# Gathering expert slot tiles by token number instead of scattering tokens into slots

## The chip, the cores and the metric

The kernel runs on one core of a Trainium2 chip. Five engines work side by side: TensorE (PE in the profile; PEld is its weight load), VectorE (DVE), ScalarE (ACT), GpSimd (POOL) and SyncE (SP). In this kernel SP issues the plain DMAs and POOL the indirect ones, whose row numbers come out of a tile in SBUF. Engines wait for one another through semaphores. The metric is the device time of one launch in microseconds (us), the median over runs.

## The reference

Two layers over 2048 tokens of width 128. The first is a top-k attention with 16 heads. The second is an ordinary attention followed by a mixture of experts, and only the end of that is touched here:

```
def _moe_mlp(x, gate_w, gate_b, w1, w2):          # x: 2048 tokens x 128, E = 8 experts, hidden 512
    logits = xf @ gate_w + gate_b
    one_hot = jax.nn.one_hot(jnp.argmax(logits, axis=-1), E, dtype=xf.dtype)
    h = jax.nn.gelu(jnp.einsum('td,edh->teh', xf, w1), approximate=True)
    y = jnp.einsum('teh,ehd->ted', h, w2)
    out = jnp.einsum('te,ted->td', one_hot, y)
...
x = x + _moe_mlp(_layernorm(x, ln2_w, ln2_b), gate_w, gate_b, w1, w2)
```

So each token goes to the one expert with the highest gate score, through two matrices with a gelu between, and the result is added to the token.

## The kernel before

The program is five instruction streams, written by hand, one for each engine; nothing reorders them. `attention(0)` and `attention(1)` take most of the time. The last 100 us are the expert stage.

Tokens lie in `xy`, 128 partitions x 16 tiles x (residual x, normalised y). When the attention is done, `router_input` normalises the last four tiles, PE turns them and computes the gate scores (`gate_scores`, L960), and DVE finds the one-hot expert of each token (`oh`) and prefix sums over the tiles (L1492 to L1504). Three matmuls (L1024 to L1027) sum them over the partitions: tokens in each expert, and each token's rank in its expert. DVE then computes how many tiles of 128 slots each expert takes, the first tile of each expert (`first_of`, L1519) and each token's place among 24 x 128 slots (`place_f`, `place_i`, L1521 to L1526). An expert's last tile may be part empty.

Then the tokens are moved, in POOL's queue order:

- L622, 16 indirect DMAs: tile by tile, the 1 KB rows (x, y) of `xy` are scattered to their places in the DRAM tensor `sorted_tokens`.
- SP waits for all 16 and loads the sorted rows back in 8 DMAs (L546): the y halves into `xs`, the x halves into `ys`, both in the SBUF tensor that held the keys (`KA` in the profile).
- L626, 16 more indirect DMAs scatter the token numbers to `slot_tokens`; the row numbers for them are computed by DVE at L1555 to L1563. SP loads them back with L548. An empty slot keeps the number 2^20.
- L631, 24 indirect DMAs, one for each slot tile: the tile's results are scattered to the rows of `out` that the token numbers name. Each waits for its tile (`s_ys`), the first also for the token numbers (`s_slot`). Numbers past 2047 write nothing.

Both DRAM tensors are filled ahead by SP (L534, L537), zeros and 2^20.

The expert loop runs over the 24 tiles. PE transposes tile j + 2 (L1037), runs the four matmuls of the first layer of tile j + 1 (L1045) and the four of the second layer of tile j (L1055). Each float32 matmul shows as two instructions. ACT scales the transposed tile (L696) and takes the gelu (L706). DVE copies the expert's weights out of `MT` into double buffers (L1540, L1547; the expert's number is read into a register first) and adds the result to the residual (L1570). All tiles of routing numbers lie in the SBUF tensor that the profile calls `Mq`.

Of the kernel before, what the change touches and what calls it, by code (L numbers as in the profile page):

```python
# [5 lines left out]
F32 = mybir.dt.float32  # L6
# [6 lines left out]
P = 128  # L13
S = 2048
# [40 lines left out]
LOADS = 4  # L55
TPL = SLOT_TILES // LOADS
# [51 lines left out]
def build(nc, in_, out):  # L108
    ctx = ExitStack()
    with ctx:  # L110
# [6 lines left out]
        def sem(name):  # L117
            return ctx.enter_context(nc.semaphore(name))
# [83 lines left out]
        xs = over_keys(SLOT_TILES * D).rearrange("p (j d) -> p j d", d=D)  # L202
        ys = over_keys(SLOT_TILES * D).rearrange("p (j d) -> p j d", d=D)
# [14 lines left out]
        zeros = over_masks(D)  # L218
# [10 lines left out]
        begun_by = sums.rearrange("p a n -> p (a n)").rearrange("p (t j) -> p t j", t=TILES)  # L229
# [10 lines left out]
        place_f = over_masks(TILES)  # L240
        place_i = over_masks(TILES).bitcast(I32)
        row_f = over_masks(TILES)
        row_i = over_masks(TILES).bitcast(I32)
        nobody = over_masks(SLOT_TILES).bitcast(I32)
        token = over_masks(TILES).bitcast(I32)
        slot_token = over_masks(SLOT_TILES).bitcast(I32)
# [23 lines left out]
        xs_rows = nc.dram_tensor("sorted_tokens", [SLOT_TILES * P, 2 * D], F32).ap()  # L270
        slot_rows = nc.dram_tensor("slot_tokens", [SLOT_TILES * P, 1], I32).ap()
# [4 lines left out]
        s_moe_w = sem("expert_weights_loaded_and_slots_cleared")  # L276
# [58 lines left out]
        s_place = sem("one_hot_then_places_ready")  # L335
        s_scat = sem("tokens_scattered")
# [8 lines left out]
        s_ids = sem("token_numbers_scattered")  # L345
        s_xr = [sem(f"residuals_loaded{i}") for i in range(LOADS)]
        s_slot = sem("slot_tokens_loaded")
# [37 lines left out]
        def _(sp):  # L385
# [146 lines left out]
            sp.wait_ge(s_id0, 7)  # L532
            for a in range(2):
                sp.dma_start(xs_rows.rearrange("(j p) (a d) -> p j a d", p=P, a=2)[:, :, a, :],  # L534
                             zeros[:, :].unsqueeze(1).to_broadcast([P, SLOT_TILES, D])).then_inc(s_moe_w, 16)
            sp.wait_ge(s_rc, 9)
            sp.dma_start(slot_rows.rearrange("(p j) o -> p (j o)", p=P), nobody[:, :]).then_inc(s_moe_w, 16)  # L537
# [3 lines left out]
            sp.wait_ge(s_scat, 16 * TILES)  # L541
            slots = xs_rows.rearrange("(j p) (a d) -> p j a d", p=P, a=2)
            for a, dst, done in ((1, xs, s_x), (0, ys, s_xr)):
                for i in range(LOADS):
                    js = slice(i * TPL, (i + 1) * TPL)
# [7 lines left out]
        def _(pool):  # L553
# [42 lines left out]
            nc.gpsimd.memset(zeros[:, :], 0.0).then_inc(s_id0, 1)  # L596
# [9 lines left out]
            pool.wait_ge(s_id0, 7)  # L606
# [7 lines left out]
            nc.gpsimd.iota(nobody[:, :], pattern=[[0, SLOT_TILES]], base=1 << 20, channel_multiplier=0).then_inc(s_rc, 1)  # L614
            nc.gpsimd.iota(token[:, :], pattern=[[P, TILES]], base=0, channel_multiplier=1).then_inc(s_rc, 1)
# [3 lines left out]
            pool.wait_ge(s_place, 2)  # L619
            pool.wait_ge(s_moe_w, 32 * E + 48)  # L620
            for t in range(TILES):
                nc.gpsimd.indirect_dma_start(xs_rows, bass.IndirectOffsetOnAxis(place_i[:, t:t + 1], 0),  # L622
                                             xy[:, t, :, :].rearrange("p a d -> p (a d)"), None).then_inc(s_scat, 16)
            pool.wait_ge(s_place, 3)
            for t in range(TILES):
                nc.gpsimd.indirect_dma_start(slot_rows, bass.IndirectOffsetOnAxis(row_i[:, t:t + 1], 0),  # L626
                                             token[:, t:t + 1], None).then_inc(s_ids, 16)
            pool.wait_ge(s_slot, 16)
            for j in range(SLOT_TILES):
                pool.wait_ge(s_ys, j + 1)  # L630
                nc.gpsimd.indirect_dma_start(out.rearrange("b s d -> (b s) d"),  # L631
                                             bass.IndirectOffsetOnAxis(slot_token[:, j:j + 1], 0), ys[:, j, :], None,
                                             bounds_check=S - 1, oob_is_err=False).then_inc(s_out, 16)
# [76 lines left out]
        def _(pe):  # L710
# [312 lines left out]
            pe.wait_ge(s_rc, 7)  # L1023
# [6 lines left out]


            def transpose_slots(j):
                if j % TPL == 0:
                    pe.wait_ge(s_x[j // TPL], 32)
# [36 lines left out]
        def _(dve):  # L1071
# [329 lines left out]
            def attention(a):  # L1401
                for G in range(GROUPS * a, GROUPS * (a + 1)):
# [161 lines left out]
            for j in range(SLOT_TILES):  # L1564
# [3 lines left out]
                if j % TPL == 0:  # L1568
                    dve.wait_ge(s_xr[j // TPL], 16)
# [36 lines left out]
```

## Time and profile before

| | us |
|---|---|
| median of 3 runs | 1389.76 (1387.97 to 1390.29) |
| the profiled execution, its own time | 1392.31 |
| its span, first to last instruction | 1390.6 |
| last matmul of the attention ends | about 1280 |
| routing, to the first indirect DMA | 1308.7 |
| first transpose of a slot tile | 1334.7 |
| last result added by DVE | 1383.6 |
| last indirect DMA issued | 1384.7 |

Times inside an execution count from its first instruction. Durations in the text come from this one execution. "Idle before" in a row is the time that the engine stood still before the instruction, and the name after the arrow is what it waited for; "issue" there means that it waited for nothing that the profile shows. The granted clock (PEclk) is 1.00 at 2.4 GHz and 0.50 at 1.2 GHz.

### The profile page before, as it was taken

How to read it: one execution, taken by the hardware profiler on the slowest of the kernel's cores; microseconds unless marked ns; L12 is line 12 of the kernel's file. 1: busy time of each engine (PE TensorE's matmuls, PEld its weight loads, DVE VectorE, ACT ScalarE, POOL GpSimd, SP SyncE). 2: the span in 40 equal slices, each digit the busy share in tenths (PEclk: the TensorE clock that was granted, in tenths of full speed). 3: DMA queues.
4: the chain of work that ended last, by engine and by line, in shares of the span. 5: the costliest groups of instructions: out<-in, count | busy, mean ns of one | idle time of the engine just before them, and what ended most of it. 6: DMA issues, size and time to landing. Idle time of an engine off the chain costs nothing.

```text
span 1390.6 us, 27573 instructions
## 1 busy us (share of the span) xinstructions
PE 1188.4 (85%) x11383; PEld 330.9 (24%) x11384; DVE 505.3 (36%) x2077; ACT 1022.7 (74%) x968; POOL 81.9 (6%) x94
## 2 busy tenths in 40 slices
PE   4842699999999999999967499999999999998257
PEld 2310122222222222222224111121112112211157
DVE  5899288517860687020027400010001003100424
ACT  2300588888889888999944099999999998997034
POOL 2100000000000000010000000000000001000366
PEclk9955699999999999999978689999999999999579
DMA  2742101101120012000004490000000000000040
GB/s 72 208 76 42 29 17 32 29 15 17 29 32 15 17 29 32 15 2 2 2 1 143 107 271 13 1 13 1 13 13 1 13 1 13 1 0 1 34 120 30
DMA packets 85076, 52.34 MB, mean 38 GB/s; under 512 B 42878, under 2 KB 81600, under 8 KB 84934
## 3 DMA queue, kind: packets, MB, share of 16 engines
q1 hardware_dynamic: 82886, 47.24, 14.9%
q0 software_dynamic: 2048, 3.16, 0.7%
q8 instruction: 95, 1.56, 0.5%
q14 instruction: 47, 0.39, 0.1%
HBM read 22.11 MB, written 19.81 MB: 30 GB/s over the span
## 4 chain that ended last, share of the span: by engine, by line
PE 61%; issue 17%; DVE 11%; ACT 7%; POOL 2%; DMA 2%; SPq 0%; POOLq 0%; DVEq 0%; ACTq 0%
PE Po L887 25%; PE SX L864 16%; ACT Pb L684 7%; PE SX L873 7%; PE Po L789 3%; DVE cand L1280 3%; PE SX L1045 2%; PE Po L1055 1%; PE Po L899 1%; PE SX L772 1%; POOL sorted_tokens L622 1%; DVE sw L1266 1%; DVE cand L1289 1%; DVE top L1288 1%; DVE Mq L1293 1%
## 5 line engine op out<-in xcount | busy, mean ns | idle before, releaser
L684 ACT ACTIVATE Pb<-SX 128x1024 f32<-128x1024 f32 (+1 forms) x854 | 959.3, 1206 | 215.2 <-PE SX L873 158.8
L887 PE MATMUL Po<-Pb,VA 128*9 128x512 f32 x4096 | 538.9, 598 | 6.6 <-DVE OT L1380 4.7
L864 PE MATMUL SX<-QA,KA 51*128 51x512 bf16 x2048 | 406.5, 388 | 35.5 <-ACT Pb L684 21.4
L1380 DVE COPY OT<-Po 128x512 f32<-128x512 f32 x32 | 22.1, 692 | 583.6 <-PE Po L887 550.2
L864 PEld LDWEIGHTS SX<-QA,KA 51*128 51x128 bf16 x2048 | 94.5, 93 | 518.6 <-ACT Pb L684 427.2
L1280 DVE MAX8 cand<-sw 128x8 f32<-128x32 f32 x1024 | 122.7, 198 | 2.2
L873 PE MATMUL SX<-MT,masking 32*32 32x512 bf16 x4096 | 112.5, 388 | 0.6 <-issue 0.6
L887 PEld LDWEIGHTS Po<-Pb,VA 128*9 128x9 f32 x4096 | 61.4, 88 | 173.2 <-issue 161.9
L578 POOL TENSOR_TENSOR rs<-ve,mhalf 128x12 f32<-128x12 f32 (+2 forms) x7 | 14.6, 2084 | 1200.4 <-DVE ve L1102 1200.4
L696 ACT ACTIVATE attT<-SX,colb 128x128 f32<-128x128 f32 x24 | 10.9, 457 | 64.9 <-PE SX L1037 64.9
L1266 DVE SCALAR_TENSOR_TENSOR sw<-Po,xy 128x512 f32<-128x512 f32 x48 | 33.2, 692 | 66.2 <-PE Po L789 63.0
L789 PE MATMUL Po<-kiT,qiT 64*128 64x512 f32 x96 | 53.9, 641 | 0.0
L873 PEld LDWEIGHTS SX<-MT,masking 32*32 32x32 bf16 x4096 | 35.3, 88 | 74.7 <-issue 74.7
L789 PE MATMUL SX<-kiT,qiT 64*128 64x512 f32 x32 | 27.6, 971 | 25.7 <-DVE sw L1266 25.2
L1288 DVE MAX8 top<-cand 128x8 f32<-128x64 f32 (+3 forms) x112 | 36.7, 328 | 3.7
L1293 DVE TENSOR_SCALAR_CACHE_REDUCE Mq<-sw,top 128x2048 bf16<-128x2048 f32 x16 | 37.5, 2346 | 0.6
L1289 DVE MATCH_REPLACE8 cand<-top,cand 128x64 f32<-128x64 f32 (+3 forms) x112 | 34.7, 310 | 0.0
L1037 PE MATMUL SX<-ident,KA 128*128 128x128 f32 x24 | 6.8, 294 | 28.8 <-DMA KA<-sorted_tokens 28.8
L718 PE MATMUL SX<-ident,att 128*128 128x128 f32 x32 | 6.0, 318 | 27.5 <-DVE att L1156 18.1
L899 PE MATMUL Po<-ident,OT 128*128 128x128 f32 x128 | 22.0, 298 | 6.9 <-DVE att L1386 5.3
L1045 PE MATMUL SX<-attT,KA 128*128 128x128 f32 x192 | 27.2, 288 | 0.3 <-ACT attT L696 0.3
L1385 DVE RECIPROCAL rec<-Po 128x16 f32<-128x16 f32 x32 | 8.2, 258 | 51.3 <-PE Po L899 51.3
(182 smaller groups left out, 628.8 us busy)
## 6 DMA issues: line engine op xcount, KB each, us to landing
KA<-k_rows SPq DMA_DIRECT2D x16, 384.0 KB, 11.7
QA<-q_rows SPq DMA_DIRECT2D x32, 192.0 KB
k_rows<-Ks SPq DMA_DIRECT2D x40, 128.0 KB, 1.8
q_rows<-Qs SPq DMA_DIRECT2D x40, 128.0 KB, 1.8
MT<-in_w SPq DMA_DIRECT2D x16, 256.0 KB, 6.9
sorted_tokens<-Mq SPq DMA_DIRECT2D x2, 1536.0 KB, 11.6
KA<-sorted_tokens SPq DMA_DIRECT2D x8, 384.0 KB, 6.4
xy<-in_x SPq DMA_DIRECT2D x4, 256.0 KB, 3.8
```

Of the source, the lines that this page charges most:

```text
L684: nc.scalar.activation(Pb[:, u % WRING:u % WRING + w, :], SX[:, u % RING:u % RING + w, :], ACT.Exp).then_inc(s_exp, 1)
L789: mm(index_bank(t, c)[:, 0:CHUNK], qiT[:, t * P:(t + 1) * P], kiT[:, c * CHUNK:(c + 1) * CHUNK], start=True, stop=True).then_inc(s_idx_ps, 1)
L864: last = mm(SX[:, u % RING, :], KA[rows, j, kt * P:(kt + 1) * P], QA[rows, j, :], start=True, stop=a == 1, skip_group_check=True)
L873: last = mm(SX[KEY_BLOCK * b:KEY_BLOCK * (b + 1), (4 * m + R) % RING, :], masking[rows, rows], MT[rows, g % 2, BLOCKS * g4 + b, :], start= ...
L887: last = mm(Po[32 * R:32 * R + VW, 0, :], VA[:, BLOCKS * g4 + rr, 4 * hq + R, :], Pb[:, (4 * m + R) % WRING, :], start=(r == 0), stop=(r = ...
L899: last = nc.tensor.transpose(Mi[:, i * P:(i + 1) * P], OT[:, i // 2, i % 2, tt * P:(tt + 1) * P], ident[:, :])
L1045: last = mm(Sp[:, j % 2, c * P:(c + 1) * P], w1s[:, j % 2, c * P:(c + 1) * P], xsT[:, j % 2, :], start=True, stop=True)
L1266: return v.scalar_tensor_tensor(out=sw[:, cols].rearrange("p (b n) -> p b n", n=P), in0=bank[:, 0:CHUNK].rearrange("p (b n) -> p b n", n=P ...
L1280: last = v.max(cand[:, 8 * at:8 * at + 8], sw[:, c * CHUNK + n:(c + 1) * CHUNK:CHUNK_STRIPES])
L1288: link(v.max(top8[:, :], best))
L1289: link(v.match_replace(best, top8[:, :], best, TAKEN))
L1293: link(v.tensor_scalar(Mq[:, t % 2, :], sw[:, :], top8[:, 7:8], None, ALU.is_lt, ALU.add, accum_out=masked_keys[:, t:t + 1]))
```

## The change

No token is scattered into slots any more. SP stores `xy` to a DRAM tensor `token_rows` in token order, four stores of 512 KB, each when its four tiles are normalised. POOL gathers each slot tile with one indirect DMA (24 of them) straight into `slots`, an SBUF tile that holds x and y of a slot side by side, so `ys` and `xs` are its two halves. Four semaphores take turns: gather j waits until gather j - 4 has landed. PE waits for each tile's own gather instead of for a quarter of the slots.

The token numbers of the slots are computed on the chip. DVE builds for each tile of tokens a one-hot 128 x 128 of the row that each token has in its slot tile (`in_row`, 16 of them in two instructions), and a 128 x 24 that has the token's number plus one in the column of its slot tile (`in_tile`). Sixteen accumulated matmuls multiply them; the sum at (row, tile) is the number plus one, zero in an empty slot. DVE turns that into `slot_source` (empty: row 0) for the gathers and `slot_target` (empty: about 2^20) for the scatters of the results. The clearing of the DRAM tensors, the number scatters and both loads back are gone.

```
+            for t in range(TILES):                                      # PE
+                if t % (TILES // 2) == 0:
+                    pe.wait_ge(s_place, 2 + 2 * t // TILES)
+                last = mm(Sp[:, 2, 0:SLOT_TILES], in_row[:, t, :], in_tile[:, t, :], start=(t == 0), stop=(t == TILES - 1))
+            last.then_inc(s_map, 1)
...
-            sp.wait_ge(s_scat, 16 * TILES)                              # SP
-            for a, dst, done in ((1, xs, s_x), (0, ys, s_xr)):
-                for i in range(LOADS):
-                    sp.dma_start(dst[:, js, :], slots[:, js, a, :]).then_inc(done[i], 16)
-            sp.wait_ge(s_ids, 16 * TILES)
-            sp.dma_start(slot_token[:, :], slot_rows.rearrange("(p j) o -> p (j o)", p=P)).then_inc(s_slot, 16)
+            for g in range(GROUPS):
+                sp.wait_ge(s_xg, 2 * GROUPS + g + 1)
+                sp.dma_start(token_rows...[:, g * TPG:(g + 1) * TPG, :], xy[:, g * TPG:(g + 1) * TPG, :, :]...).then_inc(s_rows, 16)
...
-            pool.wait_ge(s_place, 2)                                    # POOL
-            for t in range(TILES):
-                nc.gpsimd.indirect_dma_start(xs_rows, ...place_i[:, t:t + 1]..., xy[:, t, :, :]..., None).then_inc(s_scat, 16)
-            pool.wait_ge(s_place, 3)
-            for t in range(TILES):
-                nc.gpsimd.indirect_dma_start(slot_rows, ...row_i[:, t:t + 1]..., token[:, t:t + 1], None).then_inc(s_ids, 16)
-            pool.wait_ge(s_slot, 16)
+            pool.wait_ge(s_rows, 16 * GROUPS)
+            pool.wait_ge(s_qk, 2 * LUNITS)
+            pool.wait_ge(s_index, 1)
+            for j in range(SLOT_TILES):
+                if j >= GATHERS:
+                    pool.wait_ge(s_gat[j % GATHERS], 16 * (j // GATHERS))
+                nc.gpsimd.indirect_dma_start(slots[:, j, :], None, token_rows, ...slot_source[:, j:j + 1]...
+                                             ).then_inc(s_gat[j % GATHERS], 16)
+            pool.wait_ge(s_index, 2)
```

The end of POOL's queue before, from the first indirect DMA on (the names in square brackets are semaphores; a number behind x counts equal rows):

```order
L622 DMA sorted_tokens<-xy,Mq 3072x256 [waits expert_weights_loaded_and_slots_cleared,one_hot_then_places_ready]
L622 DMA sorted_tokens<-xy,Mq 3072x256 x15
L626 DMA slot_tokens<-Mq 3072x1 [waits one_hot_then_places_ready]
L626 DMA slot_tokens<-Mq 3072x1 x15
L631 DMA out<-KA,Mq 2048x128 [waits expert_output_copied,slot_tokens_loaded]
L631 DMA out<-KA,Mq 2048x128 [waits expert_output_copied] x23
```

And the end of POOL's queue of the changed kernel, from the gathers on; `KA<-token_rows` is a gather:

```order
L619 DMA KA<-token_rows,Mq 128x256 x24
L625 DMA out<-KA,Mq 2048x128 x24
L109 UNCONDITIONAL_BRANCH
```

So 56 indirect DMAs become 48, and the 24 that write results still stand behind all others in one queue. On DVE, before, from `first_of` (L1519) to the places as integers (`place_i`, L1526); `vector_chain` is DVE waiting for its own last instruction:

```order
L1519 TENSOR_REDUCE Mq<-Mq 128x8 [waits vector_chain]
L1521 SCALAR_TENSOR_TENSOR Mq<-Mq,SX 128x128 [waits vector_chain]
L1524 TENSOR_TENSOR Mq<-Mq 128x128 [waits vector_chain]
L1525 TENSOR_REDUCE Mq<-Mq 128x16 [waits vector_chain]
L1526 CAST Mq<-Mq 128x16 [waits vector_chain]
```

On DVE of the changed kernel, from `first_of` (L1518) to the two instructions that build `in_row` (the shape is that of the result):

```order
L1518 TENSOR_REDUCE Mq<-Mq 128x8 [waits vector_chain]
L1521 TENSOR_TENSOR Mq<-SX,Mq 128x128 [waits vector_chain]
L1522 TENSOR_REDUCE Mq<-Mq 128x16 [waits vector_chain]
L1523 TENSOR_TENSOR Pb<-Mq 128x256 [waits vector_chain]
L1525 TENSOR_REDUCE Mq<-Pb 128x16 [waits vector_chain]
L1526 SCALAR_TENSOR_TENSOR Mq<-Mq 128x16 [waits vector_chain]
L1528 TENSOR_TENSOR Mq<-Mq 128x128 [waits vector_chain]
L1530 TENSOR_REDUCE Mq<-Mq 128x16 [waits vector_chain]
L1531 SCALAR_TENSOR_TENSOR Mq<-Mq 128x16 [waits vector_chain]
L1533 TENSOR_TENSOR Pb<-Mq 128x384 [waits vector_chain]
L1535 TENSOR_TENSOR Pb<-Pb,Mq 128x384 [waits vector_chain]
L1539 TENSOR_TENSOR Pb<-Mq 128x1024 [waits vector_chain]
```

Four instructions stood between `first_of` and POOL's first indirect DMA; now eleven stand ahead of PE's sixteen matmuls, and one more (L1552, `slot_source`) behind them. The conversions of small integer tiles (L1488, L1489 before) now run at the start of the last group of attention.

## Rows read from the trace of the kernel before

**Rows 1.** Chain that ended last, late part: start us, us, what.

```profile
1308.69 1.21 POOL sorted_tokens L622
...
1328.01 2.40 DMA sorted_tokens<-xy,Mq
1330.43 4.21 DMA KA<-sorted_tokens
1334.69 0.49 PE SX L1037
```

**Rows 2.** Timeline of POOL (start us, us, engine line op, [idle before <- releaser]).

```profile
1308.69 1.21 POOL L622 DMA_INDIRECT sorted_tokens<-xy,Mq  x1 [14.22 <-DVE Mq L1526]
...
1329.28 0.96 POOL L626 DMA_INDIRECT slot_tokens<-Mq  x1 [0.30 <-issue]
1330.54 0.95 POOL L626 DMA_INDIRECT slot_tokens<-Mq  x1 [0.31 <-issue]
...
1348.34 0.95 POOL L626 DMA_INDIRECT slot_tokens<-Mq  x1 [0.30 <-issue]
1353.13 1.17 POOL L631 DMA_INDIRECT out<-KA,Mq  x1 [3.84 <-DVE KA L1570]
1354.61 0.99 POOL L631 DMA_INDIRECT out<-KA,Mq  x1 [0.30 <-DVE KA L1570]
1355.90 0.98 POOL L631 DMA_INDIRECT out<-KA,Mq  x1 [0.30 <-issue]
...
1371.35 1.20 POOL L631 DMA_INDIRECT out<-KA,Mq  x1 [0.30 <-issue]
1372.86 0.98 POOL L631 DMA_INDIRECT out<-KA,Mq  x1 [0.30 <-issue]
...
1384.71 0.98 POOL L631 DMA_INDIRECT out<-KA,Mq  x1 [0.30 <-issue]
```

**Rows 3.** Timeline of DVE, routing; the same columns, with operands and shapes.

```profile
1300.86 0.17 DVE L1489 TENSOR_SCALAR Mq<-Mq 128x24 f32<-128x24 int32 x1
...
1307.25 0.29 DVE L1521 SCALAR_TENSOR_TENSOR Mq<-Mq,SX 128x128 f32<-128x128 f32 x1
1307.57 0.29 DVE L1524 TENSOR_TENSOR Mq<-Mq 128x128 f32<-128x128 f32 x1
...
1308.21 0.17 DVE L1526 CAST Mq<-Mq 128x16 int32<-128x16 f32 x1
...
1308.49 0.36 DVE L1529 TENSOR_TENSOR Mq<-Mq 128x192 f32<-128x192 f32 x1
...
1312.17 0.56 DVE L1556 TENSOR_TENSOR Mq<-Mq 128x384 f32<-128x384 f32 x1
```

**Rows 4.** Timeline of PE and PEld in the same columns: gate scores, first expert tiles.

```profile
1298.76 1.78 PEld L960 LDWEIGHTS Po<-gw,xT 128*128 128x128 f32 x8 [1.31 <-DVE xT L1145]
...
1335.71 2.07 PE L1045 MATMUL SX<-attT,KA 128*128 128x128 f32 x8 [0.34 <-ACT attT L696]
...
1337.79 1.91 PE L1045 MATMUL SX<-attT,KA 128*128 128x128 f32 x8
...
1340.55 0.97 PEld L1045 LDWEIGHTS SX<-attT,KA 128*128 128x128 f32 x8
```

**Rows 5.** Stretches: us, busy (x) of PE, PEld, DVE, ACT, POOL; PEclk, DMA share, GB/s.

```profile
1298.00:1301.00 3.00, 1.88 (x8) 1.78 (x8) 1.03 (x4) 0.00 (x0) 0.00 (x0) 0.50 0.00 0
...
1339.00:1340.00 1.00, 1.00 (x8) 1.00 (x7) 0.00 (x0) 0.26 (x1) 0.70 (x2) 0.59 1.20 290
...
820.00:830.00 10.00, 9.76 (x70) 1.48 (x69) 0.00 (x0) 10.00 (x8) 0.00 (x0) 1.00 1.12 338
```

**Rows 6.** DMA issues of the page: queue, op xcount, KB each, median us to landing.

```profile
KA<-sorted_tokens SPq DMA_DIRECT2D x8, 384.0 KB, 6.4
```

**Rows 7.** Timeline of DVE in the expert loop, a copy beside POOL, and the end.

```profile
1369.39 0.63 DVE L1547 COPY KA<-MT 128x512 f32 x1
...
1383.30 0.29 DVE L1570 TENSOR_TENSOR KA<-KA,Po 128x128 f32<-128x128 f32 x1 [0.67 <-PE Po L1055]
```

**Rows 8.** Timeline of SP's queue from 1170 us on: its first row.

```profile
1330.43 8.38 SPq L546 DMA_DIRECT2D KA<-sorted_tokens  x8
```

More of the change, by code:

```diff
@@ L239, in build @@
         expert_i = over_masks(SLOT_TILES).bitcast(I32)
-        place_f = over_masks(TILES)
-        place_i = over_masks(TILES).bitcast(I32)
+        rank_f = over_masks(TILES)
+        tile_f = over_masks(TILES)
         row_f = over_masks(TILES)
[L243 to L246, printed above, removed]
+        number = over_masks(TILES)
+        lane = over_masks(P)
+        filled = over_masks(SLOT_TILES)
+        slot_source = over_masks(SLOT_TILES).bitcast(I32)
+        slot_target = over_masks(SLOT_TILES).bitcast(I32)
+        pbflat = Pb[:, :, :].rearrange("p a n -> p (a n)")
+        in_row = pbflat[:, 4 * QG:4 * QG + TILES * P].rearrange("p (t r) -> p t r", t=TILES)
+        in_tile = pbflat[:, 8 * QG:8 * QG + TILES * SLOT_TILES].rearrange("p (t j) -> p t j", t=TILES)
+        passed = pbflat[:, 9 * QG:9 * QG + TILES * TILES].rearrange("p (t k) -> p t k", t=TILES)
         qm = attT[:, :].bitcast(BF16)[:, 0:2 * P].rearrange("p (a n) -> p a n", a=2)
@@ L344, in build @@
         s_ys = sem("expert_output_copied")
-        s_ids = sem("token_numbers_scattered")
-        s_xr = [sem(f"residuals_loaded{i}") for i in range(LOADS)]
-        s_slot = sem("slot_tokens_loaded")
+        s_gat = [sem(f"slot_tile_gathered{i}") for i in range(GATHERS)]
+        s_map = sem("slot_numbers_summed")
+        s_index = sem("slot_sources_then_targets_ready")
         s_out = sem("results_scattered")
@@ L631, in _ @@
                 nc.gpsimd.indirect_dma_start(out.rearrange("b s d -> (b s) d"),
[L632 removed]
+                                             bass.IndirectOffsetOnAxis(slot_target[:, j:j + 1], 0), ys[:, j, :], None,
                                              bounds_check=S - 1, oob_is_err=False).then_inc(s_out, 16)
@@ L1029, in _ @@
                skip_group_check=True).then_inc(s_rank_ps, 1)
+            for t in range(TILES):
+                if t % (TILES // 2) == 0:
+                    pe.wait_ge(s_place, 2 + 2 * t // TILES)
+                last = mm(Sp[:, 2, 0:SLOT_TILES], in_row[:, t, :], in_tile[:, t, :], start=(t == 0),
+                          stop=(t == TILES - 1), skip_group_check=True)
+            last.then_inc(s_map, 1)
             def transpose_slots(j):
-                if j % TPL == 0:
-                    pe.wait_ge(s_x[j // TPL], 32)
+                pe.wait_ge(s_gat[j % GATHERS], 16 * (j // GATHERS + 1))
                 if j >= 2:
@@ L1420, in attention @@
                             router_input(5, 0, EARLY)
+                            dve.wait_ge(s_rc, 9)
+                            for numbers in (full, slot, number, lane):
+                                last = v.tensor_scalar(numbers[:, :], numbers[:, :].bitcast(I32), 1.0, None, ALU.mult)
+                            link(last)
                     for s in range(GSTEPS):
@@ new lines, in _ @@
+            link(v.tensor_tensor(in_tile, tile_f[:, :].unsqueeze(2).to_broadcast([P, TILES, SLOT_TILES]),
+                                 slot[:, :].unsqueeze(1).to_broadcast([P, TILES, SLOT_TILES]), ALU.is_equal))
+            link(v.tensor_tensor(in_tile, in_tile, number[:, :].unsqueeze(2).to_broadcast([P, TILES, SLOT_TILES]),
+                                 ALU.mult))
+            for half in range(2):
+                ts = slice(half * TILES // 2, (half + 1) * TILES // 2)
+                v.tensor_tensor(in_row[:, ts], row_f[:, ts].unsqueeze(2).to_broadcast([P, TILES // 2, P]),
+                                lane[:, :].unsqueeze(1).to_broadcast([P, TILES // 2, P]), ALU.is_equal
+                                ).then_inc(s_place, 1)
```

88 lines of the change are left out of this document (39 added, 49 removed).

## The prediction

> **What bounds the kernel now.** I read the page first: PE is busy for 85% of the span, ACT for 74%, but that is the attention, which the change leaves alone. All edits lie behind the attention's end near 1280 us or under its cover, so the question is which chain of work sets the end from 1300 us on. The chain of waits names it: POOL's 16 token scatters from 1308.69, the last one's landing (2.40 us), SP's load back (4.21), then PE's expert loop from 1334.69 [rows 1] until DVE's last addition, started at 1383.30 [rows 7]. The second thing to read is POOL's own timeline, because all indirect DMAs stand in its queue [rows 2]. It issues one about every 1.265 us (1330.54 less 1329.28: 0.96 of work, 0.30 between two), in the result scatters one every 1.29. Its 32 first DMAs last until 1349.3; it stands 3.84 us for the numbers to come back; its 24 scatters take 1353.13 to 1384.71. So in the kernel before two chains end almost together: PE's loop (results at 1383.6) and POOL's queue (last issue 1384.71). The span ends 5.9 us behind that last issue, and I leave that as it is. Shortening one chain alone brings little: the sum must be made on both.
>
> **The routing gets longer.** L1488 and L1489 leave the path; DVE's start on the scores moves up by about 0.17 us (1300.86 + 0.17 is just ahead of L1492) [rows 3], so `first_of` is followed at 1307.08 instead of 1307.25. From there eleven instructions, priced by shape from [rows 3], with 0.03 between dependent ones: 128 columns cost 0.29, 192 cost 0.36, 384 cost 0.56, 16 cost 0.17. That is 0.157 + n/960, which gives 0.42 for 256 and 1.22 for 1024 columns. Four of 128 columns (L1521, L1522, L1528, L1530): 1.28. Two of 256 (L1523, L1525): 0.90. Two of 16 (L1526, L1531): 0.40. Two of 384 (L1533, L1535): 1.18. Half of `in_row` (L1539): 1.22. Sum 4.98, so PE may start at 1312.1. The second half of `in_row` is ready at 1313.2, while PE still works on the first eight matmuls, so it costs nothing.
>
> **PE's sixteen matmuls** are 32 instructions, each with its load of 128 weight columns, and 24 moving columns. The nearest rows are the gate scores, 8 columns, clock 0.50: 1.78 us for 8, so 0.222 each [rows 4, 5]. At full clock the loop's row is 0.97 for 8, so 0.12 [rows 4]. The bounds are 32 x 0.222 = 7.1 and 32 x 0.12 = 3.8 us. PE has rested since 1305.9, so it starts at 0.50. In the expert loop it came from rest, worked unbroken from 1335.71, and the level rose within 1339 to 1340 [rows 5], behind 8 + 1 + 8 instructions and one or two more [rows 4]. I take 18 at 0.222 and 14 at 0.12: 5.7 us. The sum is ready at 1317.8. L1552 and POOL's start behind it: L1526 started at 1308.21 and POOL at 1308.69 [rows 2, 3], 0.48. **First gather: 1318.3, that is 9.6 us later than the first scatter before.**
>
> **POOL's queue.** What an indirect DMA that gathers costs to issue no row shows. Scatters of 1 KB rows and of 4-byte rows both take 0.96, those of 512 bytes 0.98, the longest 1.21 [rows 2]. The issue does not depend on the bytes, so I take 0.96 for a gather too; the bounds are 0.85 (an estimate, as far below as half the extra of the longer rows is above) and 1.21. The 16 token scatters took 1308.69 to 1329.28, 16 x 1.265 + 0.35, so 24 gathers take 30.7 us. The 32 issues that they replace lasted from 1308.69 to about 1349.6 (1348.34 + 1.265), 40.9: **10.2 us less**. The stand for the numbers, 1349.6 to 1353.13, goes: `slot_target` is ready before 1319. **3.5 less**. The 23 intervals between result scatters took 31.6; some waited for DVE at the end. With no wait they are 21 x 1.29 plus two longer ones (1.48 at 1353.13, 1.51 at 1371.35): 30.0 to 30.1. **1.6 less.** POOL's sum: +9.6 - 10.2 - 3.5 - 1.6 = **-5.7 us**. In places: gathers 1318.3 to 1349.0, last scatter issued 1379.0, span end 1384.9.
>
> **PE's chain is then no longer late.** Gather 0 lands about 2.4 us behind its issue (the scatter's landing, [rows 1]), near 1321; PE transposes tile 1 near 1322.3 and begins the first layer at 1322.5, where it was 1335.71: 13.2 us earlier. A tile takes PE 1.9 us and a gather comes every 1.27, so later tiles are there in time. The last addition would start at 1370.1, nearly 9 us ahead of POOL's last scatter. That is what the queue's order does: the scatter of tile 0, ready at 1328, waits behind 24 gathers until 1349. The big gain of the chain that the profile shows as last goes into waiting results.
>
> **What costs nothing.** SP's three early stores fall near 1183; SP issues nothing from 1170 to 1330 [rows 8]. The fourth is released near 1296.5 and is 512 KB; by the load's 6.4 us for 384 KB [rows 6] it lands by 1305, 13 us ahead of need. Beyond that cover each us would delay every gather by one. The clearing stores moved 338 GB/s at 820 to 830 while ACT was busy 10.00 of 10 us [rows 5]: nothing gained. Four small conversions fall where DVE is idle. DVE's weight copies for tiles 0 and 1 now start near 1319.5 and are done by 1321.5, just ahead of PE; 1 us late would still fall into PE's 9 us of slack.
>
> **Rivals.** (1) *The gather's issue is dearer.* At 1.21 instead of 0.96 for each of 24: +6.0, 1390.1, no change. For it: nothing but the occasional long row. Chance 0.07. (2) *Landing paces the gathers*, the one that ends slower. Gather j waits for j - 4; four issues are 5.06 us. At the scatter's 2.4 us there is room; at the 6.4 us of loads from DRAM [rows 6] each of the five rounds behind the first lasts 6.7 instead of 5.06: +8.2, 1392.3. It turns slower than before from a landing of 5.9 us. Against it: those loads went out together, 8 deep; a gather is 128 KB. Chance 0.05. (3) *VectorE's copies stop POOL.* In the loop DVE copies 512 columns twice in 1.9 us (0.43 each), 32 copies during the gathers. If each held an issue for its length for the 76% of time in which POOL issues: +10.5, 1394.6. Against it: number scatters beside these copies took 0.95 like those ahead of them [rows 2]; it is the copy that once took 0.63 [rows 7]. Chance 0.03. (4) *The queue doesn't bind*: if gathers issued much faster, PE's chain would end it, at most 13 us earlier, 1376.6; all 24 gathers would have to take 22 us. Chance 0.03.
>
> The Trainium skill (SBUF — State Buffer, "Who interferes with whom") says that a VectorE copy in a two-port mode and GpSimd's writing of descriptors shut each other out, the later one waiting. That is rival 3; by the rows the trace shows the wait on VectorE's side only. The Trainium skill (DMA: Bandwidth & Descriptors, "Anatomy of one DMA") gives 2.0 us plus bytes over 436 GB/s for a GpSimd DMA, by which a gather of 128 KB would land in 2.3 us, an estimate; it speaks against rival 2 and agrees with the scatter's 2.40.
>
> **The numbers.** Forecast, chance 0.82: 5.7 us less. The profiled execution took 1392.31 and would take 1386.6; its offset to the median (1389.76) stays, so 1384.1. Its own range: the matmuls at either clock are -1.9 or +1.4, an issue of 0.85 would be -2.6, medians of few runs scatter by 1: 1382 to 1387. For 8 in 10 I take 1381.5 to 1388, with some of rival 1. A measurement of this kernel can tell about 0.2% (2.8 us) from no change. Faster by more: 0.82 (the forecast but for 0.03 of it, and rival 4). Within: 0.10. Slower: 0.08.
>
> **What would show it.** Right: first gather near 1318, gathers every 1.27 us, no wait between them, first result scatter near 1349 and 24 without an idle gap, PE's last matmul about 9 us ahead of the last scatter, the chain of waits through POOL. Wrong: gather rows over 1.0 us or with a releaser "DMA", PE idle in the loop for a gather, sixteen matmuls outside 3.8 to 7.1 us, or results ready behind POOL.

## The result and the profile after

| | before | changed |
|---|---|---|
| median over 8 runs each | 1390.25 (1387.97 to 1391.53) | 1385.70 (1383.49 to 1387.00) |
| ratio, 95% interval | | 0.9966 (0.9956 to 0.9977) |
| the profiled execution, its own time | 1392.31 | 1386.98 |
| its span | 1390.6 | 1385.3 |

The changed kernel is faster by 4.6 us, a third of a per cent, with an interval of 3.2 to 6.1 us (what the ratio's bounds take off 1390.25). The prediction said 1384.1, in a range of 1381.5 to 1388.0.

The end of the attention falls at slightly different times in two executions, so places are best counted from one instruction just ahead of the routing: POOL's last square-root guess. Before, it starts at:

```profile
1293.09 1.38 POOL L578 TENSOR_TENSOR rs<-ve,mhalf 128x4 f32<-128x4 f32 x1 [114.26 <-DVE ve L1102]
```

The timeline of POOL in the changed kernel (start us, us, engine line op, in brackets the idle time before and its releaser), from that instruction to the last issue:

```profile
1292.51 1.38 POOL L571 TENSOR_TENSOR rs<-ve,mhalf 128x4 f32<-128x4 f32 x1 [114.36 <-DVE ve L1101]
1319.86 1.17 POOL L619 DMA_INDIRECT KA<-token_rows,Mq  x1 [25.96 <-DVE Mq L1556]
...
1349.09 0.94 POOL L619 DMA_INDIRECT KA<-token_rows,Mq  x1 [0.30 <-DVE KA L1582]
1350.34 1.02 POOL L625 DMA_INDIRECT out<-KA,Mq  x1 [0.30 <-issue]
...
1380.05 0.98 POOL L625 DMA_INDIRECT out<-KA,Mq  x1 [0.30 <-issue]
```

24 gathers last 1350.34 - 1319.86 = 30.5 us, the 23 intervals between result scatters 29.7. Between any two of the 48 stand 0.30 us and no more; in [rows 2] there was a stand of 3.84. POOL's queue is one unbroken row from 1319.86 on, and the span ends 5.25 us behind its last issue. The waits of POOL from 1300 us on (us in total, times, longest) say the same: apart from the one long wait for the routing, there is nothing but the gap of 0.30, to whatever it is put down, and no row names a DMA.

```profile
POOL KA L619 <- DVE Mq L1556: 26.0, 1, 26.0
POOL KA L619 <- issue: 6.7, 22, 0.3
POOL out L625 <- issue: 6.1, 20, 0.3
POOL out L625 <- DVE KA L1582: 1.2, 4, 0.3
```

DVE's timeline shows the routing (answering to [rows 3]), the instruction that frees POOL, and the last addition (answering to [rows 7]):

```profile
1306.52 0.29 DVE L1521 TENSOR_TENSOR Mq<-SX,Mq 128x128 f32<-128x128 f32 x1
...
1310.33 2.36 DVE L1539 TENSOR_TENSOR Pb<-Mq 128x1024 f32<-128x1024 f32 x2
...
1318.74 0.18 DVE L1552 TENSOR_SCALAR Mq<-SX 128x24 int32<-128x24 f32 x1 [4.98 <-PE SX L1028]
...
1372.44 0.29 DVE L1582 TENSOR_TENSOR KA<-KA,Po 128x128 f32<-128x128 f32 x1 [0.67 <-PE Po L1054]
```

PE's timeline has the sixteen matmuls (32 instructions) and the start of the expert loop, to be read beside [rows 4]:

```profile
1311.61 7.02 PE L1028 MATMUL SX<-Pb 128*128 128x24 f32 x32 [6.49 <-DVE Pb L1539]
1322.95 0.48 PE L1036 MATMUL SX<-ident,KA 128*128 128x128 f32 x1 [4.32 <-DMA KA<-token_rows,Mq]
1324.20 0.48 PE L1036 MATMUL SX<-ident,KA 128*128 128x128 f32 x1 [0.77 <-DMA KA<-token_rows,Mq]
1324.47 1.92 PE L1044 MATMUL SX<-attT,KA 128*128 128x128 f32 x8
```

Stretches of the same execution (us, busy and count of PE, PEld, DVE, ACT, POOL, then the granted clock, DMA share, GB/s), as in [rows 5]:

```profile
1316.00:1318.00 2.00, 2.00 (x11) 2.00 (x11) 0.00 (x0) 0.00 (x0) 0.00 (x0) 0.50 0.00 0
1327.00:1329.00 2.00, 2.00 (x12) 2.00 (x11) 0.00 (x0) 1.03 (x3) 1.39 (x3) 0.52 0.38 123
1329.00:1331.00 2.00, 2.00 (x20) 2.00 (x20) 1.05 (x3) 0.87 (x2) 1.70 (x2) 1.00 0.47 127
```

The clock stayed at 0.50 for all of the 7.02 us of matmuls, at 0.219 us an instruction, and rose only in the expert loop, near 1329. The view of the gathers by their line gives durations in ns (least, median, most) and how long they took to land:

```profile
L619 POOL DMA_INDIRECT KA<-token_rows,Mq x24: 942/946/1174, 1319.9 to 1349.1; - x24
...
  PE SX L1036: 5.1, 2
...
DMA to landing us min/median/max: 2.7/3.0/5.5
```

PE waited for two tiles only, the first two. This trace holds the landing of six gathers out of 24; the repeat below has them all. The chain of waits of the changed kernel is read last, because it misleads here:

```profile
1363.09 0.91 PE Po L1054 x8
...
1364.02 0.30 DVE KA L1582
...
1364.60 0.98 POOL out L625
...
1380.05 0.98 POOL out L625
```

From 1364.60 on it runs through POOL. Ahead of that it goes over PE's expert loop, because the scatter at 1364.60 began 0.28 us behind an addition (1364.02 + 0.30). POOL had issued without a break since 1319.86, so it would have started that scatter then anyway. Which of the two really sets the end has to be measured.

### The profile page after: what moved, and what is told of

It is laid out like the page before. It is cut to its first block, busy times and chain, and to the rows that moved or that the text cites. A ratio compares the mean times of both kernels' runs of the same rounds, so it can differ in the third digit from the quotient of the medians.

```text
span 1385.3 us, 27643 instructions
## 1 busy us (share of the span) xinstructions
PE 1195.3 (86%) x11415; PEld 338.3 (24%) x11416; DVE 508.7 (37%) x2085; ACT 1022.6 (74%) x968; POOL 73.4 (5%) x85
## 4 chain that ended last, share of the span: by engine, by line
PE 65%; DVE 11%; issue 11%; ACT 9%; DMA 1%; POOL 1%; SPq 0%; POOLq 0%; DVEq 0%; ACTq 0%
PE Po L881 27%; PE SX L858 18%; ACT Pb L678 9%; PE SX L867 7%; PE Po L783 3%; DVE cand L1279 3%; PE Po L893 2%; PE SX L1044 1%; PE Po L1054 1%; PE SX L766 1%; DVE sw L1265 1%; DVE cand L1288 1%; PE Po L906 1%; POOL out L625 1%; DVE top L1287 1%
## 5 line engine op out<-in xcount | busy, mean ns | idle before, releaser
L783 PE MATMUL SX<-kiT,qiT 64*128 64x512 f32 x32 | 27.6, 972 | 25.7 <-DVE sw L1265 25.2
L1054 PE MATMUL Po<-KA,Pb 128*128 128x128 f32 x192 | 25.7, 279 | 0.0
```

Of the source, the lines that this page charges most:

```text
L783: mm(index_bank(t, c)[:, 0:CHUNK], qiT[:, t * P:(t + 1) * P], kiT[:, c * CHUNK:(c + 1) * CHUNK], start=True, stop=True).then_inc(s_idx_ps, 1)
L1054: last = mm(Po[:, j % 2, 0:D], hT[:, j % 2, c * P:(c + 1) * P], w2s[:, j % 2, c * D:(c + 1) * D], start=(c == 0), stop=(c == 3), skip_grou ...
```

## The experiments

Each run's places count from the start of its own POOL guess, as above (after: 1380.05 - 1292.51 = 87.54). "Median" is beside the median of the kernel before on the same chip. Places are from one execution each; medians are of 2 to 10 runs, and of 2 only for the 24 longer tiles and for half of the gathers.

| run | first indirect DMA | last result scatter | last addition | median | before | ratio (95%) |
|---|---|---|---|---|---|---|
| before | 15.60 | 91.62 | 90.21 | | | |
| changed | 27.35 | 87.54 | 79.93 | 1385.70 | 1390.25 | 0.9966 (0.9956 to 0.9977) |
| changed, again | 27.34 | 87.75 | 80.15 | 1386.02 | 1391.49 | 0.9964 (0.9953 to 0.9975) |
| numbers alone | 15.46 | 92.14 | 90.72 | 1390.27 | 1390.72 | 0.9998 (0.9988 to 1.0008) |
| PE longer, 6 tiles | 27.32 | 87.88 | 84.91 | 1385.15 | 1391.16 | 0.9958 (0.9942 to 0.9975) |
| PE longer, 24 tiles | 27.32 | 102.39 | 100.97 | 1398.88 | 1391.16 | 1.0056 (1.0035 to 1.0077) |
| half of the gathers | 27.33 | 80.99 | 79.58 | 1378.37 | 1391.16 | 0.9909 (0.9889 to 0.9928) |
| two in flight | 27.32 | 98.05 | 80.00 | 1395.67 | 1391.16 | 1.0033 (1.0020 to 1.0046) |
| bfloat16 one-hots | 23.30 | 83.89 | 75.17 | 1382.18 | 1391.49 | 0.9939 (0.9924 to 0.9954) |
| PE kept busy | 24.07 | 84.16 | 76.56 | 1382.00 | 1390.72 | 0.9939 (0.9921 to 0.9957) |
| target later | 27.36 | 87.58 | 79.97 | 1385.34 | 1391.49 | 0.9958 (0.9943 to 0.9972) |
| bfloat16, target later | 23.29 | 83.92 | 75.87 | 1382.78 | 1391.49 | 0.9937 (0.9921 to 0.9953) |
| index wait first | 26.72 | 87.35 | 78.47 | 1384.69 | 1389.30 | 0.9960 (0.9945 to 0.9975) |
| waits apart | 26.71 | 86.79 | 78.46 | 1385.69 | 1389.30 | 0.9966 (0.9953 to 0.9979) |

**The changed kernel again**, with no edit, as the mark for the others on its chip.

> The changed kernel itself, as the measure for the runs beside it. Both theories: 4 to 5 us below the kernel before, last result scatter near 1380, last addition of DVE near 1372.4.

It repeats the result: places within 0.22 us of the first execution.

**Is it POOL's queue that sets the end?** The first probe lengthens PE's work without touching POOL: each of the first six tiles runs its four first-layer matmuls twice, with the same result.

```diff
-                for c in range(4):
+                for c in range(8 if j < 6 else 4):
+                    c = c % 4
```

> The first layer's matmuls are run twice for slot tiles 0 to 5: 8 more instructions of 0.11 us each, 0.89 us for a tile, 5.3 us more work for PE in the loop. Q (POOL's queue sets the end, PE has 7.6 us of slack): last addition near 1377.7, last scatter still near 1380, time as the changed kernel within 1 us. P (PE's loop sets the end): 5.3 us more than the changed kernel.

DVE's and POOL's timelines in this run:

```profile
1375.29 0.29 DVE L1583 TENSOR_TENSOR KA<-KA,Po 128x128 f32<-128x128 f32 x1 [0.67 <-PE Po L1055]
```

```profile
1290.38 1.38 POOL L571 TENSOR_TENSOR rs<-ve,mhalf 128x4 f32<-128x4 f32 x1 [114.39 <-DVE ve L1102]
...
1378.26 0.98 POOL L625 DMA_INDIRECT out<-KA,Mq  x1 [0.30 <-issue]
```

The last addition moved by 5.0 us (84.91 against 79.93), the last scatter by 0.34 (0.13 against the repeat), the ratio by nothing that its interval can tell. PE's expert loop is not the bound, though the chain of waits goes through it.

**Where would it become one?** The same edit for all 24 tiles (`8 if j < 24 else 4`).

> The same for all 24 tiles: 21.4 us more work for PE. Q: the slack of 7.6 us is used up first, last scatter near 1394.3, 14 us more than the changed kernel. P: 21.4 us more.

Additions moved by 21.0, the last scatter by 14.85. The difference, 6.2 us, is PE's slack. The changed kernel's own rows give it too: a scatter that waits for its tile starts 1.4 us behind the addition (102.39 - 100.97 here, 91.62 - 90.21 before), and in the changed kernel it started 7.6 behind. The waits of POOL show the new bound:

```profile
POOL out L625 <- DVE KA L1583: 15.4, 9, 1.8
```

**How much do gathers cost?** Tiles 12 to 23 take the rows of tiles 0 to 11, and only 12 gathers are issued; the second half of the tiles is thus computed from other tokens.

```diff
-            for j in range(SLOT_TILES):
+            for j in range(SLOT_TILES // 2):
...
-                pe.wait_ge(s_gat[j % GATHERS], 16 * (j // GATHERS + 1))
+                if j < SLOT_TILES // 2:
+                    pe.wait_ge(s_gat[j % GATHERS], 16 * (j // GATHERS + 1))
...
-                nc.tensor.transpose(X[:, j % 2, 0:P], xs[:, j, :], ident[:, :]).then_inc(s_xsT_ps, 1)
+                nc.tensor.transpose(X[:, j % 2, 0:P], xs[:, j % 12, :], ident[:, :]).then_inc(s_xsT_ps, 1)
...
-                v.tensor_tensor(ys[:, j, :], ys[:, j, :], Po[:, j % 2, 0:D], ALU.add).then_inc(s_ys, 1)
+                v.tensor_tensor(ys[:, j, :], ys[:, j % 12, :], Po[:, j % 2, 0:D], ALU.add).then_inc(s_ys, 1)
```

> Only slot tiles 0 to 11 are gathered; tiles 12 to 23 take the rows of tiles 0 to 11 again, so the output of those is not the reference's. POOL issues 36 indirect DMAs, 15 us less. Q: POOL is done with them early, PE's loop becomes the end; last scatter near 1373, 7 us less than the changed kernel. P: no change, as PE's loop is the same.

12 gathers at 1.25 are 15 us of queue, yet the last scatter moved by only 6.55: PE's slack of 6.2, and 0.35 by which the additions themselves came earlier. Now scatters wait for results, 15 times:

```profile
POOL out L625 <- DVE KA L1583: 11.8, 15, 0.9
```

So two bounds lie 6.2 us apart, and a shorter queue earns no more than that.

**One part alone.** In the kernel before, the token numbers come from the matmuls (the number scatters and the load of numbers are gone), but tokens are still scattered and loaded back as before.

```diff
-            for t in range(TILES):
-                nc.gpsimd.indirect_dma_start(slot_rows, bass.IndirectOffsetOnAxis(row_i[:, t:t + 1], 0),
-                                             token[:, t:t + 1], None).then_inc(s_ids, 16)
-            pool.wait_ge(s_slot, 16)
+            pool.wait_ge(s_ids, 1)
...
+            pe.wait_ge(s_place, 3)
+            for t in range(TILES):
+                last = mm(Sp[:, 2, 0:SLOT_TILES], in_row[:, t, :], in_tile[:, t, :], start=(t == 0),
+                          stop=(t == TILES - 1), skip_group_check=True)
+            last.then_inc(s_slot, 1)
```

> The kernel before with one part of the change: the token numbers come from the sixteen matmuls, the tokens are still scattered and loaded back. POOL issues 40 indirect DMAs, 16 fewer than before and 8 fewer than the changed kernel; PE's loop starts near 1334.7 as before. By POOL's queue alone it would end first of all (16 x 1.27 less than before). By both chains: PE's last addition near 1383.5 sets the end, last scatter near 1384, within 1 us of the kernel before. So: no change from before, though POOL issues the fewest.

No change: 0.9998 (0.9988 to 1.0008), with 16 indirect DMAs and the stand for the numbers gone. POOL's waits and the first of its result scatters tell where they went:

```profile
POOL out L629 <- DVE KA L1583: 28.1, 17, 15.6
```

```profile
1344.99 1.07 POOL L629 DMA_INDIRECT out<-KA,Mq  x1 [15.57 <-DVE KA L1583]
```

POOL now stands for 15.6 us until the first result and is paced by PE's loop from there, and that loop ends as late as before (last addition 90.72 against 90.21). Two chains ended together in the kernel before; shortening POOL's alone bought nothing. The change pays because it shortens both.

**Does the landing pace the gathers?** `GATHERS = 4` becomes `GATHERS = 2`: gather j waits for j - 2.

> A gather waits for the one two before it in place of four. One landing took 2.8 us from its issue. If landing paces them: a gather each (2.8 + 0.3) / 2 = 1.56 us for 1.25, 22 x 0.31 = 6.8 us more, last scatter near 1387. If the landings seen (median 3.0, longest 5.5) are what POOL's wait sees, 9 us or more. If gathers land within two issues (2.5 us): 0. With four in flight the same landing leaves 2 us of room, so this gives the price and the distance of that rival.

```profile
1316.68 1.18 POOL L619 DMA_INDIRECT KA<-token_rows,Mq  x1 [25.94 <-DVE Mq L1556]
1318.16 0.95 POOL L619 DMA_INDIRECT KA<-token_rows,Mq  x1 [0.30 <-issue]
1320.15 0.95 POOL L619 DMA_INDIRECT KA<-token_rows,Mq  x1 [1.04 <-DMA KA<-token_rows,Mq]
...
1357.71 1.02 POOL L625 DMA_INDIRECT out<-KA,Mq  x1 [0.30 <-DVE KA L1582]
```

The view of the gathers by their tile counts 18 waits for a landing:

```profile
  DMA KA<-token_rows,Mq: 15.9, 18
...
DMA to landing us min/median/max: 2.7/3.0/4.0
```

24 gathers took 1357.71 - 1316.68 = 41.0 us, 1.71 each, and the last scatter came 10.5 us later (98.05 against 87.54). The mechanism is there, at the dearer of the two prices expected. A pair takes 3.42 us, where the cheaper price had 3.1 (2.8 to land, 0.3 to the next issue). The 0.3 holds: the first gather landed 3.2 us behind its issue, and the third was issued 3.47 behind it. It is the landings that are longer.

With four in flight, 5.0 us are to be had; a landing would have to reach some 4.7 us (an estimate: 5.0 less 0.3) before POOL waits. In the changed kernel's rows above no DMA is named. But the late gathers land later than the median tells. In the repeat the first 17 landed within 2.7 to 4.1 us, and of the last six its view says:

```profile
L619 POOL DMA_INDIRECT KA<-token_rows,Mq x6: 942/946/972, 1343.2 to 1349.5; - x6
...
DMA to landing us min/median/max: 4.4/5.4/6.1
```

Its last gather did wait, for a landing, by 0.07 us more than the usual gap, and there is one such wait in the run with the index wait first:

```profile
1349.49 0.94 POOL L619 DMA_INDIRECT KA<-token_rows,Mq  x1 [0.37 <-DMA KA<-token_rows,Mq]
```

So four in flight just suffice here: in the repeat only the last five landings pass 4.7 us, and no gather waits for the last four. The last six slot tiles are also the ones that hold no token for this input. Stretches of the changed kernel, the second over the last scatters:

```profile
1362.00:1370.00 8.00, 8.00 (x74) 8.00 (x73) 4.50 (x14) 4.22 (x8) 6.16 (x7) 1.00 0.14 47
1374.00:1381.50 7.50, 0.00 (x0) 0.00 (x0) 0.00 (x0) 0.00 (x0) 5.50 (x6) 0.68 0.02 0
```

The scatters of these six tiles move 0 GB/s, where full tiles move 47. Their gathers read row 0 for all 128 slots; whether that is why they land late, no run shows. These tiles take 6 x 1.25 + 6 x 1.29 = 15 us of POOL's queue (an estimate), and no run here leaves them out.

**Why did sixteen matmuls take 7.0 us?** First, another type: `in_row` and `in_tile` in bfloat16, the number split into 128 x tile and the rest so that each part is exact, side by side as 48 columns, and joined by two small DVE instructions behind.

```diff
-        in_row = pbflat[:, 4 * QG:4 * QG + TILES * P].rearrange("p (t r) -> p t r", t=TILES)
+        in_row = pbflat[:, 4 * QG:4 * QG + TILES * P // 2].bitcast(BF16).rearrange("p (t r) -> p t r", t=TILES)
+        parts = pbflat[:, 6 * QG:6 * QG + TILES * SLOT_TILES].bitcast(BF16).rearrange("p (t a j) -> p t a j", t=TILES, a=2)
...
-                last = mm(Sp[:, 2, 0:SLOT_TILES], in_row[:, t, :], in_tile[:, t, :], start=(t == 0),
+                last = mm(Sp[:, 2, 0:2 * SLOT_TILES], in_row[:, t, :], parts[:, t].rearrange("p a j -> p (a j)"), start=(t == 0),
...
-            summed = Sp[:, 2, 0:SLOT_TILES]
+            summed = total[:, :]
+            link(v.tensor_copy(total[:, :], Sp[:, 2, SLOT_TILES:2 * SLOT_TILES]))
+            link(v.scalar_tensor_tensor(out=total[:, :], in0=Sp[:, 2, 0:SLOT_TILES], scalar=float(P), in1=total[:, :],
+                                        op0=ALU.mult, op1=ALU.add))
```

> The sixteen matmuls in bf16 (token number split into tile and partition + 1, 48 moving columns). Theory Q (POOL's queue of 48 indirect DMAs sets the end, and it starts when the matmuls are done): matmuls from 7.0 us to about 2 us, of which most hide behind the second half of in_row; DVE does one more product of 384 columns and two more small instructions (+0.9). First gather 3.5 to 4.5 us earlier, last scatter and time the same 3.5 to 4.5 us less than the changed kernel. Theory P (PE's expert loop sets the end): the loop starts earlier by the same amount, so this run alone does not tell Q from P; it tells whether the start of the gathers carries through to the end one to one. If something else sets the end, 0.

```profile
1307.47 0.50 PE L1033 MATMUL SX<-Pb 128*128 128x48 bf16 x8 [6.96 <-DVE Pb L1546]
1308.61 0.50 PE L1033 MATMUL SX<-Pb 128*128 128x48 bf16 x8 [0.63 <-DVE Pb L1546]
```

Sixteen instructions of 0.06 us in place of 32 of 0.219, at the same clock of 0.50; PE even waits for DVE's second half. The first gather comes 4.05 us earlier, the last scatter 3.65, and the median is 3.8 below that of the changed kernel on the same chip (1382.18 against 1386.02). The queue passes most of the gain on.

**Second, the clock.** Float32 as it was, but PE runs four idle matmuls of 512 columns (8 instructions, their output not read) while DVE builds the one-hots.

```diff
+            for i in range(4):
+                mm(Sp[:, 3, :], before[:, :], xT[:, 0:QG], start=True, stop=True, skip_group_check=True)
```

> Four float32 matmuls of 512 columns on data that nobody reads are put between the rank sums and the sixteen matmuls, where PE rested 6.5 us. Clock theory (the sixteen took 7.0 us because the granted clock was 0.50 all through; at 1.00 they take 32 x 0.12 = 3.8): clock 1.00 for all or most of them, first gather and time up to 3.2 us less than the changed kernel. Rival (they are bound by something else, as the accumulation in one bank): still 7 us, time the same or up to 0.5 us more.

PE's timeline, then stretches:

```profile
1304.05 5.35 PE L1026 MATMUL SX<-xT,Mq 128*128 128x512 f32 x8
1310.74 3.75 PE L1030 MATMUL SX<-Pb 128*128 128x24 f32 x32 [1.35 <-DVE Pb L1541]
```

```profile
1303.00:1306.00 3.00, 3.00 (x8) 1.97 (x9) 1.50 (x7) 0.00 (x0) 0.00 (x0) 0.50 0.00 0
1306.00:1309.00 3.00, 3.00 (x6) 1.05 (x5) 2.72 (x9) 0.00 (x0) 0.00 (x0) 0.74 0.00 0
1311.00:1313.00 2.00, 2.00 (x21) 2.00 (x20) 1.79 (x5) 0.00 (x0) 0.00 (x0) 1.00 0.00 0
```

The same 32 instructions take 3.75 us at a clock of 1.00, where they took 7.02 at 0.50; that is 0.117 each, the 0.12 of [rows 4]. The clock had risen during the idle matmuls and did not fall in the 1.35 us between. First gather 3.28 us earlier, last scatter 3.38. So 3.3 us of the 7.0 were the clock's.

**What stands between DVE's result and POOL's start?** Here 1319.86 less the end of L1552 at 1318.92: 0.94 us, where the kernel before had 0.31 (1308.69 less 1308.38, [rows 2, 3]). Two suspects were tried. The first: L1553 to L1556, the target's three instructions, which run in that gap; the next two kernels move them behind the first weight copies, in float32 and with the bfloat16 one-hots.

```diff
-            pool.wait_ge(s_index, 2)
+            pool.wait_ge(s_place, 4)
...
-            link(v.tensor_scalar(filled[:, :], summed, 0.0, float(1 << 20), ALU.is_equal, ALU.mult))
-            link(v.scalar_tensor_tensor(out=filled[:, :], in0=summed, scalar=-1.0, in1=filled[:, :], op0=ALU.add,
-                                        op1=ALU.add))
-            v.tensor_copy(slot_target[:, :], filled[:, :]).then_inc(s_index, 1)
```

> Only the three small DVE instructions for the scatter targets move behind the first four weight copies, so that nothing but slot_source (0.18 us) lies between the matmuls and POOL. The first gather began 0.41 us after the end of the last of them and 0.94 us after slot_source. If POOL was held by them: first gather 0.5 to 0.6 us earlier and the time 0.6 us less (at the edge of what 5 rounds tell). If POOL's start costs 0.9 us by itself: 0.

> The two edits together, as a candidate to beat both kernels. Q: the sum of their effects, 4 to 5 us less than the changed kernel, near 1381, and 8 to 10 us less than the kernel before.

DVE's and POOL's timeline in the float32 one:

```profile
1317.98 0.18 DVE L1552 TENSOR_SCALAR Mq<-SX 128x24 int32<-128x24 f32 x1 [4.98 <-PE SX L1028]
```

```profile
1319.09 1.20 POOL L619 DMA_INDIRECT KA<-token_rows,Mq  x1 [25.98 <-DVE Mq L1552]
```

The gap stayed at 0.93 (1318.16 to 1319.09) and the times stayed with those of the kernels without the move, in float32 and in bfloat16 (1382.78, where near 1381 was expected): not these. The second: the order of POOL's waits. In the changed kernel it waits for the stores, for the attention's last read of the keys, and last for the index; here the index comes first.

```diff
+            pool.wait_ge(s_index, 1)
             pool.wait_ge(s_rows, 16 * GROUPS)
             pool.wait_ge(s_qk, 2 * LUNITS)
-            pool.wait_ge(s_index, 1)
```

> Only the order of POOL's three waits ahead of the first gather changes: slot_source first, then the stored rows and the scores, which are long fulfilled. In every kernel with gathers POOL began 0.93 us after slot_source was written, against 0.31 in the kernels that scatter tokens. If each wait that POOL passes behind the last one to come costs time: the 0.93 changes. If the time belongs to a first gather as such: 0.93 stays. At most 0.6 us either way in the time, below what 3 rounds tell; the row decides.

DVE's and POOL's timeline there:

```profile
1316.57 0.18 DVE L1552 TENSOR_SCALAR Mq<-SX 128x24 int32<-128x24 f32 x1 [4.98 <-PE SX L1028]
```

```profile
1317.06 1.17 POOL L619 DMA_INDIRECT KA<-token_rows,Mq  x1 [25.33 <-DVE Mq L1552]
```

A second way leaves the order and puts a small instruction of POOL behind the first two waits, so that the index's wait stands alone.

```diff
             pool.wait_ge(s_rows, 16 * GROUPS)
             pool.wait_ge(s_qk, 2 * LUNITS)
+            nc.gpsimd.memset(zeros_small[:, :], 0.0)
             pool.wait_ge(s_index, 1)
```

> POOL passes the two fulfilled waits early and runs one small memset (128 x 8) behind them, so that only the wait for slot_source stands before the first gather. If the three waits together made the 0.93 us: 0.31, and the first gather 0.6 us earlier. If POOL's long rest or a gather as such made it: 0.93 stays.

DVE's and POOL's timeline there:

```profile
1318.20 0.18 DVE L1554 TENSOR_SCALAR Mq<-SX 128x24 int32<-128x24 f32 x1 [4.98 <-PE SX L1030]
```

```profile
1298.39 0.10 POOL L616 MEMSET Mq<- 128x8 f32 x1 [5.03 <-DMA token_rows<-xy]
1318.68 1.17 POOL L621 DMA_INDIRECT KA<-token_rows,Mq  x1 [20.19 <-DVE Mq L1554]
```

In both the gap is 0.31 and 0.30 (1316.75 to 1317.06; 1318.38 to 1318.68), and the first gather comes 0.63 us earlier. Two waits written ahead of the late one, both fulfilled 20 us earlier, cost 0.62 together. The kernel before agrees with its 0.31: it too has two waits there, but the late one, for the places, comes first in its code. By what mechanism this happens, the traces don't show. The memset's row also dates the stores: the last one had landed by 1298.39, 20 us ahead of need. The last scatter comes 0.19 and 0.75 us earlier, and the repeat of one kernel alone moved it by 0.21; in the time 0.6 us doesn't show (0.9960 and 0.9966).

Gathering two slot tiles with one indirect DMA, which the bound on POOL suggests first, was not tried and stays open.

**The fastest versions** that compute the same result are the bfloat16 one-hots (0.9939 to the kernel before; 0.9937 with the target later) and the busy PE (0.9939), about 3.8 us below the changed kernel (1382.18 against 1386.02 on one chip; for the busy PE by the ratios, 0.0027 x 1390). They were not combined. Both attack the same 7.0 us, and bfloat16 leaves 1.0 of it.

## Why the prediction was right, and where its terms were off

The call was right: faster, and inside the range. The time was 1.6 us above the forecast (1385.70 against 1384.1). Of this 0.5 is the median of the kernel before, 1390.25 over eight runs where the forecast started from 1389.76 over three; the gain in the medians was 4.6 where 5.7 was forecast. From the guess to the last scatter, before has 91.62 and the changed kernel 87.54: **4.1 us less, where the sum said 5.7.** Step by step:

- *Both chains must be shortened, POOL's queue ends it.* Right, and shown from three sides: numbers alone 0.9998, PE 5.0 us later with no change, half of the gathers earlier by 6.55.
- *Routing, eleven instructions, 4.98 us.* Right: 5.09 us from L1521's start to PE's (1306.52 to 1311.61), with PE's own start in it. Counted from the guess PE started at 19.10, predicted 19.01: +0.1.
- *Sixteen matmuls, 5.7 us.* **This step failed in size.** It took the clock to rise behind 18 instructions, by the example of the expert loop, and it did not rise at all: 7.02 us. The upper bound of 7.1, 32 at 0.222, was the value. +1.3. With the clock up, 3.75 were measured, the lower bound.
- *L1552 to POOL's start, 0.48.* **Off as well**: 1.12 (1319.86 - 1318.74), since the late wait stands behind two others there, while in the kernel before, where the 0.48 was taken, it stands first (0.62 of it went when the order was changed). +0.6, and 0.1 from PE to L1552. With the two tenths, these put the first gather at 27.35 where the prediction has 25.2.
- *24 gathers at 0.96, 30.7.* Right: 0.95 in the median and 30.5 in all, -0.2. That a gather costs the queue what a scatter of any size does was argued only from scatters; it holds.
- *The stand for the numbers, 3.5.* It is gone.
- *23 intervals of scatters, 30.0 to 30.1.* 29.7, -0.3: the longer ones near 1371 did not come.
- Sum of the deviations: 0.1 + 1.3 + 0.1 + 0.6 - 0.2 - 0.3 = 1.6, so 5.7 becomes 4.1.
- *Span's end 5.9 behind the last issue.* 5.25; it is 5.2 in all the kernels with 24 gathers, 5.9 before, and 4.5 with the numbers alone, so it varies by more than it was allowed to. With this and with the attention, which ended 0.58 earlier in this execution (POOL's guess starts anywhere from 1287.90 to 1293.10 in the executions here), the profiled span fell by 5.3 (4.1 + 0.65 + 0.58). The agreement of that with 5.7 is partly luck; the medians, 4.6 apart, are not far from the 4.1.
- *PE's chain ends nearly 9 us ahead.* 7.6, of which 1.4 is no slack: 6.2 us, measured twice. Its start was late by the first gather's delay and by the landing.
- *Landing 2.4.* 3.0 in the median of the six recorded and 2.8 of all 24 in the repeat, 2.7 the least, up to 6.1 for the empty tiles at the end.
- *What costs nothing* (stores, clearing, conversions, weight copies): nothing in POOL's row waits for any of it. The last store had landed by 1298.39, forecast by 1305. Yet the wait for the stores is one of the two that stand ahead of the index's, so it has a part in the 0.6 above.
- *Signs of being wrong.* Two showed in small: gather rows over 1.0 us (the first at 1.17, one at 1.02), and in the repeat one releaser "DMA", for 0.07 us. Neither changes the sum.

The rivals: *dearer issue* fell (0.95, not 1.21). *Landing paces the gathers* is a real mechanism. By the prediction's own terms POOL would wait from a landing of 4.8 us on (5.06 less 0.3), and the change would lose from 5.9 on; with the measured 5.0 for four issues and a gain of 4.1 these become 4.7 and 5.5 (estimates). In the repeat only the last five gathers reach that, and four of these no gather waits for; with two in flight it came true, at 10.5 us, and made the kernel slower than before (1.0033, 1.0020 to 1.0046). *VectorE's copies stop POOL* fell: of the 24 gathers beside 512-column copies the median lasts 0.946 us, and only the first 1.17, as a first issue behind a rest did before (1.21). By the Trainium skill (SBUF — State Buffer, "Who interferes with whom") a copy in a two-port mode that has begun first shuts GpSimd out for the whole instruction. If these copies ran in such a mode, which no row names (they took 0.43 us, where the prediction's 0.157 + n/960 gives 0.69), the trace doesn't agree on POOL's side: no issue in the loop is longer by a copy's 0.43 us. *The queue doesn't bind* fell by the longer PE.

For the landing, the Trainium skill (DMA: Bandwidth & Descriptors, "Anatomy of one DMA") gave an estimate of 2.3 us for 128 KB; the trace's 3.0 in the median (2.8 in the repeat), with 2.7 the least, lies above it.

## What to carry to other kernels

When two chains end within some microseconds of each other, as here (1.4 us between them), an edit on one of them can be worth nothing until the other is shortened too: cost both, and test with a probe that lengthens one and leaves the other. A queue that issued without a stand was the bound even where the chain of waits walked past it; count its instructions, since each indirect DMA cost 1.25 to 1.29 us of POOL's queue, for rows of 1 KB, 512 bytes or 4 bytes and for tiles without a token. A short burst of matmuls behind a rest, like the 7 us here, is safer priced at the lower clock throughout, and can be made shorter by its type or by work ahead of it. Look at the last landings and not at their median before you set how many gathers are in flight.

## What the runs showed of the hardware that was not expected

- 32 unbroken float32 instructions over 7.0 us stayed at a granted clock of 0.50, behind a rest of 6.49 us. The expert loop behind it, from 1324.20, was granted 0.50 until 1327, 0.52 to 1329 and 1.00 from there. After four matmuls of 512 columns and a pause of 1.35 us the burst ran at 1.00. Why the clock rose in the loop and not in the burst, no run here separates.
- Waits that were fulfilled 20 us earlier cost POOL 0.62 us, for two of them, when they stood ahead of the one that came late (0.93 against 0.31 and 0.30).
- Gathers of 1 KB rows landed 3.0 us behind their issue in the median where the last scatter of the same rows took 2.40 [rows 1], and with two in flight a pair took 3.42 us. In the repeat the six gathers that read one row 128 times each landed after 4.4 to 6.1 us.
